# Pairwise products of two samples per matmul, and a memset between gathers, in a recommendation tower

## The diff under test

- `gram` takes two samples per matmul: 64 columns of weights (two samples of 27 features padded to 32), 54 moving columns. Two output strips of 64 partitions and four PSUM banks take the place of four strips and two banks. Each matmul also makes the products between its two samples, which nobody reads. The samples are reordered on the host so that the blocks come out in order.
- The block transposes become four, each over 32 partitions, for every tile; the last tile is no longer split.
- `gram(t+1)` is one piece ahead of the second half of layer 1 of tile t. Gathered groups from 8 on are turned through the one bank `ps_z`, and later than before.
- `w2`, `zz` and the dense weights move to other buffers; `xt` is padded to 32 features, with the pads zeroed by VectorE.
- GpSimd zeroes an unread tile of 128x256 after every gather.

```diff
-AFTER_LOOKUP = [[], [], [], [0], [1], [2], [3], [4], [5], [6, 7], [8], []]
-IN_GRAM = [9]
+AFTER_LOOKUP = [[], [], [], [0], [1], [2], [3], [4], [5], [6], [7], []]
+IN_GRAM = [8]
-BEFORE_GRAM = [[], [], []]
-AFTER_LAYER2 = [[10, 11, 12], [13, 14, 15], []]
+BEFORE_GRAM = [[], [], [15]]
+AFTER_GRAM = [[9, 10], [12, 13], []]
+AFTER_LAYER2 = [[11], [14], []]
...
+        def rows_bank(g):
+
+            return ps_gram[:, g % 2, :] if g < EARLY_GROUPS else ps_z[:, 0, :]
...
                         bass.IndirectOffsetOnAxis(ids_sb[:, t, f:f + 1], 0),
                     ).then_inc(group_landed[g], 16)
+
+                    if paced:
+                        pool.wait_ge(unread_written, paced)
+                    paced += 1
+                    pool.memset(unread[:, :], 0.0).then_inc(unread_written, 1)
...
-                for s in range(SPB):
-                    for j in range(P // NPAD):
-                        b = t * P + j * NPAD + half * SPB + s
-                        x = xt[:, b // RUN, :, b % RUN]
-                        last = pe.matmul(ps_gram[j * NPAD:j * NPAD + N, half, s * N:(s + 1) * N], x, x,
+                for s in range(NPAD):
+                    for j in range(2):
+                        q = (t * P + 2 * NPAD * j) // RUN + s // RUN * 2
+                        last = pe.matmul(ps_gram[2 * NPAD * j:2 * NPAD * (j + 1), s // SPB, s % SPB * 2 * N:(s % SPB + 1) * 2 * N],
+                                         xt_rows[:, q * NPAD:(q + 2) * NPAD, s % RUN], xt[:, q:q + 2, 0:N, s % RUN],
                                          start=True, stop=True)
...
                 layer1_pairs(t, 0)
                 for g in BEFORE_GRAM[t]:
-                    turn_group(g)
-                gram(t + 1, 0)
+                    turn_group(g, t + 1)
+                gram(t + 1)
+                for g in AFTER_GRAM[t]:
+                    turn_group(g, t + 1)
                 layer1_pairs(t, 1)
-                gram(t + 1, 1)
                 for half in range(2):
                     layer2(t, half)
                 for g in AFTER_LAYER2[t]:
-                    turn_group(g)
+                    turn_group(g, t + 1)
...
-            dve.memset(ps_gram[:, :, 0:SPB * N], 0.0).then_inc(gram_zeroed, 1)
+            dve.memset(xt[:, :, N:, :], 0.0).then_inc(pads_zeroed, 1)
...
-                blocks = ps_gram[:, :, 0:SPB * N].rearrange("p k (s m) -> p m k s", m=N)
-                if t < TILES - 1:
-                    dve.transpose(zz[:, 0:N, :], blocks).then_inc(blocks_turned, 1)
-                    dve.wait_ge(blocks_turned, t + 1)
-                else:
-
-                    dve.transpose(zz[:, 0:FIRST_ROWS, :], blocks[:, 0:FIRST_ROWS]).then_inc(blocks_turned, 1)
-                    dve.transpose(zz[:, FIRST_ROWS:N, :], blocks[:, FIRST_ROWS:N]).then_inc(blocks_turned, 1)
-                    dve.wait_ge(blocks_turned, t + 2)
+                blocks = ps_gram[:, :, 0:SPB * 2 * N].rearrange("p k (s i m) -> p i m k s", i=2, m=N)
+                for j in range(P // NPAD):
+                    rows = slice(j * NPAD, (j + 1) * NPAD)
+                    last = dve.transpose(zz[rows, 0:N, :], blocks[rows, j % 2])
+                last.then_inc(blocks_turned, 1)
+                dve.wait_ge(blocks_turned, t + 1)
```

More of the change, by code:

```diff
@@ L62 @@
 UNIT_RING = 2
+NU = len(UNITS)
 IDROW_RING = 3
@@ L93 @@
 assert sum(GROUP_SIZES) == len(SOURCES)
-AFTER_LOOKUP = [[], [], [], [0], [1], [2], [3], [4], [5], [6, 7], [8], []]
-IN_GRAM = [9]
+AFTER_LOOKUP = [[], [], [], [0], [1], [2], [3], [4], [5], [6], [7], []]
+IN_GRAM = [8]
 IN_GAP = []
-BEFORE_GRAM = [[], [], []]
-AFTER_LAYER2 = [[10, 11, 12], [13, 14, 15], []]
+BEFORE_GRAM = [[], [], [15]]
+AFTER_GRAM = [[9, 10], [12, 13], []]
+AFTER_LAYER2 = [[11], [14], []]
 ORDER = sum(AFTER_LOOKUP, []) + IN_GRAM + IN_GAP
 for _t in range(TILES - 1):
-    ORDER += BEFORE_GRAM[_t] + AFTER_LAYER2[_t]
+    ORDER += BEFORE_GRAM[_t] + AFTER_GRAM[_t] + AFTER_LAYER2[_t]
+TURNED_BEFORE_Z = [len(sum(AFTER_LOOKUP, []) + IN_GRAM + IN_GAP)]
+for _t in range(TILES - 1):
+    TURNED_BEFORE_Z.append(TURNED_BEFORE_Z[-1] + len(BEFORE_GRAM[_t] + AFTER_GRAM[_t] + AFTER_LAYER2[_t]))
 assert ORDER == list(range(len(GROUPS)))
@@ L108 @@
 WARM_UP = 13
+EARLY_GROUPS = sum(len(groups) for groups in AFTER_LOOKUP)
+POSITIONS = np.arange(B).reshape(B // (2 * NPAD), 2, NPAD // RUN, RUN).transpose(0, 2, 1, 3).ravel()
 HIGH, LOW = PARTS = range(2)
@@ L127 @@
 FIRST_COPIES = sum(at < P for _, _, at in TRIANGLE)
-FIRST_ROWS = FIRST_COPIES * TRI
 BY_VECTOR = len(TRIANGLE) - 2
@@ L152, in packed_w1, with build @@
     return np.ascontiguousarray(np.stack(chunks, axis=1))
-def build(nc, dense_by_column, ids, ids_by_table, tables, w1, w2, columns, identity, out):
+def build(nc, dense_by_column, dense_by_position, ids, ids_by_table, tables, w1, w2, columns, identity, out):
     with ExitStack() as ctx:
@@ L165, in build @@
         row_id = sb("row_id", [P, ROW_COLUMNS], F32)
-        distance = sb("distance", [VP, 2, B], F32)
+        distance = sb("distance", [P, 2, B], F32)
         first_abs = sb("first_abs", [P, 1], F32)
@@ L172, in build @@
         rows_sb = sb("rows_sb", [P, ROWS_RING, len(GATHERED), D], F32)
-        xt = sb("xt", [P, B // RUN, N, RUN], F32)
+        xt = sb("xt", [P, B // RUN, NPAD, RUN], F32)
+        xt_rows = xt[:, :, :, :].rearrange("p q n r -> p (q n) r")
         table_sb = sb("table_sb", [P, TABLE_RING, CH * D], F32)
@@ L177, in build @@
         onehot = sb("onehot", [VP, UNIT_RING, SLOTS, B], F32R)
-        zz = table_sb[:, 0, 0:(N + 1) * NPAD].rearrange("p (m n) -> p m n", n=NPAD)
+        w1_dense = [idrow[:, u % IDROW_RING, :, :].bitcast(F32).rearrange("p i b -> p (i b)") for u in (NU - 3, NU - 2)]
+        zz = distance[:, :, :].rearrange("p i b -> p (i b)")[:, 0:(N + 1) * NPAD].rearrange("p (m n) -> p m n", n=NPAD)
+        w2_sb = table_sb[:, 0, 0:M1 * H2].rearrange("p (m n) -> p m n", n=H2)
         z = table_sb[:, 1, 0:ZC * P]
@@ L185, in build @@
         h2 = table_sb[:, 3, 0:TILES * H2].rearrange("p (t m b) -> p t m b", t=TILES, m=M2)
-        w1_sb = sb("w1_sb", [P, ZC + 2, H1], F32)
+        w1_sb = sb("w1_sb", [P, ZC, H1], F32)
         w1d = sb("w1d", [P, H1], F32)
-        w2_sb = sb("w2_sb", [P, M1, H2], F32)
+        dense_at = w1d
         columns_sb = sb("columns_sb", [P, M1 + 2 * M2], F32)
@@ L198, in build @@
         ps_a = bank("ps_a", 2)
-        ps_rows = bank("ps_rows", 2)
-        ps_gram = bank("ps_gram", 2)
+        ps_gram = bank("ps_gram", 4)
         ps_z = bank("ps_z")
         ps_h2 = bank("ps_h2")
-        SPB = NPAD // 2
+        SPB = NPAD // 4
+        def rows_bank(g):
+            return ps_gram[:, g % 2, :] if g < EARLY_GROUPS else ps_z[:, 0, :]
         ids_landed = sem("ids_landed")
@@ L209, in build @@
         dense_landed = sem("dense_landed")
+        dense_at_landed = sem("dense_at_landed")
+        w1_dense_landed = sem("w1_dense_landed")
         w1_landed = sem("w1_landed")
@@ L215, in build @@
         zeros_ready = sem("zeros_ready")
-        gram_zeroed = sem("gram_zeroed")
+        pads_zeroed = sem("pads_zeroed")
         w1d_summed = sem("w1d_summed")
@@ L255, in z_bank @@
         def z_bank(t, c):
-            return ps_rows[:, 0, :] if t == TILES - 1 and c == 0 else ps_z[:, 0, :]
+            return ps_h2[:, 0, BANK - P:] if t == TILES - 1 and c == 0 else ps_z[:, 0, c * P:(c + 1) * P]
         def h2_block(t, m):
-            return ps_rows[:, 1, 0:P] if t == TILES - 1 and m == M2 - 1 else ps_h2[:, 0, m * P:(m + 1) * P]
+            return ps_gram[:, 3, 0:P] if t == TILES - 1 and m == M2 - 1 else ps_h2[:, 0, m * P:(m + 1) * P]
         def y_row(t):
@@ L275, in load_first_table @@
             queue.dma_start(table_sb[a:b, 0, 0:n], rows[a:b, :]).then_inc(table_landed[0], 16)
+        unread = sb("unread", [P, 256], F32)
+        unread_written = sem("unread_written")
         block = ctx.enter_context(nc.Block())
@@ L301, in _ @@
                 load_table(h)
-            sp.dma_start(dense_sb[:, :], dense_by_column).then_inc(dense_landed, 16)
+            sp.dma_start(dense_at[:, :], dense_by_position).then_inc(dense_at_landed, 16)
             sp.dma_start(ident_sb[:, :], identity).then_inc(ident_landed, 16)
@@ L305, in _ @@
                 load_table(h)
-            sp.dma_start(w1_sb[:, :, :], w1).then_inc(w1_landed, 16)
+            sp.dma_start(dense_sb[:, :], dense_by_column).then_inc(dense_landed, 16)
+            sp.dma_start(w1_sb[:, :, :], w1[:, 0:ZC, :]).then_inc(w1_landed, 16)
+            for i, u in enumerate((NU - 3, NU - 2)):
+                sp.wait_ge(onehot_ready, BEFORE_UNIT[u] + COMPARED[u])
+                sp.wait_ge(distance_ready, u + 1)
+                sp.dma_start(w1_dense[i], w1[:, ZC + i, :]).then_inc(w1_dense_landed, 16)
+            sp.wait_ge(part_ready[LOW], 2 * ((NOH - 1) // TABLE_RING * TABLE_RING + 1))
             sp.dma_start(w2_sb[:, :, :], w2).then_inc(layers_landed, 16)
@@ L322, in _ @@
```

(80 more changed lines are left out.)

## The program it belongs to

```python
e = jnp.stack([tbl_0[ids[:, 0]], ..., tbl_25[ids[:, 25]]], axis=1)      # 512 x 26 x 128
combined = jnp.concatenate([dense[:, None, :], e], axis=1)              # 512 x 27 x 128
inter = jnp.einsum('bnd,bmd->bnm', combined, combined)[:, TRIU_I, TRIU_J]
h = jnp.concatenate([dense, inter, dense], axis=1)                      # 512 x 607
h = jnp.maximum(h @ W_top1 + b_top1, 0.0)                               # 512
h = jnp.maximum(h @ W_top2 + b_top2, 0.0)                               # 256
y = h @ W_top3                                                          # 1
```

## Where the time went without the edit

| | |
|---|---|
| time, median of three | 111.4 us (111.3 to 111.69) |
| the profiled execution | 111.73 us, span 109.9 us |
| PE busy | 102.1 us, 93% of the span |
| DVE busy | 57.8 us, 53% |
| ACT busy | 50.7 us, 46% |
| POOL busy | 58.2 us, 53% |
| gathers (L328) | 57.6 us busy in 56, 1029 ns each |
| products (L389) | 16.5 us busy in 1024 records |
| granted clock of TensorE | full in all slices |

### Profiler output for the unedited kernel

The page is one execution under the profiler, slowest core; times in us unless marked ns, Lnnn a source line. Parts: engine busy times, 40 slices in busy tenths (PEclk is TensorE's granted clock), DMA queues, the critical chain, the costliest instruction groups (busy, mean ns, idle before and its releaser), DMA issues.

```text
span 109.9 us, 3511 instructions
## 1 busy us (share of the span) xinstructions
PE 102.1 (93%) x1525; PEld 85.0 (77%) x1525; DVE 57.8 (53%) x124; ACT 50.7 (46%) x104; POOL 58.2 (53%) x64
## 2 busy tenths in 40 slices
PE   5999989999999999999986989998999979999991
PEld 2366558688888888888985879997899969997970
DVE  3799999999999986997000510035002700151020
ACT  3737993994993973975402032005420172005530
POOL 2587777777777777877777677776300000000000
PEclk9999999999999999999999999999999999999999
DMA  4899999999999999951222111221200000000000
GB/s 79 272 278 276 235 261 255 231 248 248 237 238 237 235 233 297 368 211 51 58 66 55 52 49 54 69 55 49 54 6 0 6 0 0 6 6 0 6 0 1
DMA packets 5535, 13.96 MB, mean 127 GB/s; under 512 B 1712, under 2 KB 2100, under 8 KB 5392
## 3 DMA queue, kind: packets, MB, share of 16 engines
q1 hardware_dynamic: 3558, 9.88, 35.0%
q0 software_dynamic: 1792, 3.67, 13.2%
q10 hardware_dynamic: 170, 0.18, 0.9%
HBM read 13.73 MB, written 0.00 MB: 125 GB/s over the span
## 4 chain that ended last, share of the span: by engine, by line
PE 76%; DVE 11%; ACT 5%; issue 3%; DMA 2%; DVEq 0%; ACTq 0%
PE ps_a L354 35%; PE ps_gram L389 15%; PE ps_a L427 11%; DVE onehot L543 9%; PE ps_h L443 5%; PE ps_rows L368 5%; DVE part_sb L552 3%; DMA idrow<-ids_by_table 2%; PE ps_a L416 2%; ACT table_sb L673 2%; PE ps_h L457 1%; ACT xt L635 1%; ACT table_sb L654 1%; PE ps_h L470 1%; PE ps_rows L457 1%
## 5 line engine op out<-in xcount | busy, mean ns | idle before, releaser
L328 POOL DMA_INDIRECT rows_sb<-tbl,ids_sb x56 | 57.6, 1029 | 19.1 <-issue 16.8
L354 PE MATMUL ps_a<-onehot,part_sb 125*128 125x512 f32 (+2 forms) x212 | 49.8, 386 | 0.7 <-DVE part_sb L552 0.5
L354 PEld LDWEIGHTS ps_a<-onehot,part_sb 125*128 125x128 f32 x212 | 37.3, 188 | 9.9 <-DVE part_sb L552 2.1
L543 DVE TENSOR_SCALAR onehot<-idrow,row_id 125x1024 fp32r<-125x1024 int16 (+1 forms) x51 | 31.5, 673 | 2.7 <-DMA idrow<-ids_by_table 1.6
L389 PE MATMUL ps_gram<-xt 128*27 128x27 f32 x1024 | 16.5, 228 | 1.6 <-issue 1.6
L593 DVE TENSOR_SCALAR table_sb<-ps_a,columns_sb 128x128 f32<-128x128 f32 x8 | 2.4, 347 | 28.9 <-PE ps_a L427 28.9
L389 PEld LDWEIGHTS ps_gram<-xt 128*27 128x27 f32 x1024 | 15.4, 150 | 2.8 <-issue 2.0
L552 DVE TENSOR_TENSOR part_sb<-table_sb,part_sb 125x512 fp32r<-125x512 f32 (+1 forms) x24 | 16.1, 693 | 1.2 <-ACT part_sb L607 1.2
L628 ACT COPY xt<-ps_a 128x512 f32<-128x512 f32 (+2 forms) x13 | 7.2, 554 | 17.4 <-PE ps_a L354 17.4
L607 ACT CAST part_sb<-table_sb 125x1024 fp32r<-125x1024 f32 (+2 forms) x13 | 13.0, 1006 | 2.9 <-DMA table_sb<-tbl 2.9
L427 PE MATMUL ps_a<-table_sb,w_sb 128*128 128x128 f32 x96 | 12.9, 283 | 0.3
(11 more groups left out here) (35 smaller groups left out, 36.9 us busy)
## 6 DMA issues: line engine op xcount, KB each, us to landing
table_sb<-tbl SPq DMA_DIRECT2D x11, 448.0 KB
idrow<-ids_by_table SPq DMA_DIRECT2D x5, 256.0 KB, 9.1
w_sb<-w SPq DMA_DIRECT2D x1, 1280.0 KB, 12.5
rows_sb<-tbl,ids_sb POOLq DMA_INDIRECT x56, 6.9
table_sb<-tbl SPq DMA_DIRECT2D x1, 560.0 KB
table_sb<-tbl SPq DMA_DIRECT2D x10, 52.0 KB
w_sb<-w SPq DMA_DIRECT2D x1, 512.0 KB, 11.8
dense_sb<-dense_by_column SPq DMA_DIRECT2D x1, 256.0 KB, 9.6
```

The source lines that it names most:

```text
L328: pool.indirect_dma_start(rows_sb[:, t % ROWS_RING, GATHERED.index(f), :], None, tables[f], bass.IndirectOffsetOnAxis(ids_sb[:, t, f:f + 1 ...
L354: last = pe.matmul(ps_a[:, (h + piece) % 2, a:b], parts_sb[part][:, w, c * D:(c + 1) * D], unit_onehot(u, c)[:, member, a:b], start=(part ...
L543: dve.tensor_scalar(unit_onehot(u, c), idrow[0:VP, w, 0:n, :], row_id[0:VP, first + c:first + c + 1], None, ALU.is_equal).then_inc(onehot_ ...
```

## Timing with the edit

The edit cost 29.6% of the run time.

The changed kernel takes 146.8 us (144.01 to 149.82 in ten runs) against 111.76 us by the medians. It is slower by 35 us, beyond the range. The ratio is 1.2962, with a 95% interval of 1.2838 to 1.3085; it compares only the fast runs of each kernel (of the changed one 143.96 to 145.96 us), so it is smaller than 146.8 / 111.76.

The account below looks back on a forecast made before the run. The prediction took GpSimd's gathers with memsets to bound the last tile: 102.5 us landing, 1.1 turn and copy, 3.2 product, 6.8 to z, 9.4 to the end, 123 us span, about 123.5; it forecast 122.5 us, range 114 to 131.

Parts of the forecast that it names:

- the path: GpSimd's gathers, each followed by a memset, set when tile 3's products start; last landing near 102.5 us, turn and copy 1.1.
- the sum: Landing 102.5, turn and copy 1.1, product 3.2, 6.8 to z, 9.4 to the end: 123 us of span, about 123.5 us.
- the way to the first transpose of `z`: From the end of the last product to the first transpose of z: 6.8 us expected, 3.0 before the change.
- The product: Products with twice the columns and two strips: 25 ns a record, 3.2 us a tile against 3.9, a small gain.
- The transposes: Four VectorE transposes over 32 partitions priced like one over 128 each: 4.3 us against 1.08, not covered by layer 2.
- The gathers: On GpSimd, memsets use up about 17 us of slack; last gather starts at 100 us and lands near 102.5.
- A memset: The 128x256 memset after each gather on GpSimd costs 0.42 us, estimated from another engine's rate.

## Afterwards

### Why the prediction was wrong in size, though not in sign

**Main cause.** Slower was right; by how much was not. The step that failed is the path: the forecast let the gathers of GpSimd set the start of the last tile's products, at 103.6 us, and added the dearer products and transposes behind it for that one tile. In the trace these products start at 122.4 us, set by TensorE's own chain, which pays for them in each of four tiles: the products of a tile take 7.9 us instead of about 4, and the four transposes leave TensorE waiting and its granted clock down. The span was 147.8 us and the sum 123; of these 24.8 us the start of the last products makes 18.8, the products themselves 4.7 (7.9 against 3.2), the way to the first transpose of `z` 0.1 and the rest 1.2.

Put back alone, one transpose over 128 partitions gave 133.5 us, one sample a matmul 138.1, and no memset 142.1: 12.1, 6.9 and 3.4 us less by the ratios to the kernel before. All three together gave 123.75 (21.4 less). Splitting the products into halves again gave 120.8, against 111.5 for the kernel before on the same chip. The traces say the same without the early part, whose length varies: from the first product to the end they take 54.5 us before the change and 85.4 after it, 72.6 with one transpose, 76.1 with one sample a matmul, and 85.3 without the memset.

**The product (forecast 25 ns a record, 3.2 us a tile).** This is the term that was furthest off. Doubling the columns and halving the strips was expected to cost less than it saved in records. Measured were 62 ns, 7.9 us.
| weight by moving columns | strips | us for records | ns a record | ns a record and strip |
|---|---|---|---|---|
| 27 x 27 (before) | 4 | 1.97 to 2.18 for 128 | 15.4 to 17.0 | 62 to 68 |
| 32 x 27 | 4 | 2.12 to 2.26 for 128 | 16.6 to 17.7 | 66 to 71 |
| 27 x 54 | 4 | 6.91 for 256 | 27.0 | 108 |
| 32 x 54 | 4 | 6.95 for 256 | 27.1 | 109 |
| 64 x 27 | 2 | 7.88 for 128 | 61.6 | 123 |
| 64 x 54 (changed) | 2 | 7.92 for 128 | 61.9 | 124 |
| 64 x 64 | 2 | 7.93 for 128 | 62.0 | 124 |
| 64 x 54, one strip after the other | 2 in turn | 15.17 for 128 | 118.5 | 119 |

So a matmul that holds two samples takes twice as long in its strip as one that holds one, and there are half as many strips: a sample, two records before and one after, went from 31 to 34 ns (2 x 15.4 to 2 x 17.0) to 62 ns. With the 64 weight columns of a sample pair side by side in memory the products still took 6.58 us a tile, 51 ns a record; moving columns side by side were not tried, so how much of the slow rate is due to the 16 bytes stays open. The strips' independence is what the Trainium skill states (TensorEngine Tiling (Array Packing), "Key Properties": different tiles can load weights and multiply in parallel); the last row agrees, 15.17 us where alternating strips took 7.9.

**The transposes (forecast 4.3 us for four, 6.8 us from the last product to the turn of z).** Right: each took 1.077 us over 32 partitions against 1.083 over 128, 4.35 us in a row, and from the end of the last product (130.3 us) to that turn (137.2 us) went 6.9 us. The Trainium skill bears on it (VectorE: DVE Perf Modes, "Why `tensor_reduce` can't reduce along partition axis": work streams along the free dimension, each partition a lane of its own), and these two numbers agree. What the forecast left out is that the same exposure recurs in the tiles between, where TensorE waited 2.94 us, and that its granted clock then stood at 0.50, the 1.2 GHz level: the twelve layer-1 records behind took 2.93 us instead of about 1.6, so that one tile lost over 4 us to its transposes. Those waits and the low clock behind them were both gone with a single transpose, and the tile period fell from 21.3 to 17.0 us.

**The gathers (forecast: the last one lands near 102.5 us, and the last tile waits for it).** Wrong. A memset took 0.38 us on the mean, near the 0.42 forecast, but the pause ahead of a gather shrank from 0.30 to 0.17 us, so that the last gather began at 93.35 and not at 100 us. And the chain it was to hold up came much later: the last group was turned at 121 us. The memset cost time only early, where TensorE waited 3.5 us for the sixth group (1.8 to 2.7 in the other traces with the memset) and VectorE's compares went from 673 to 763 ns; with the memset out the compares took 671 ns and the first product began at 55.3 us again instead of 62.4.

**The form of the sum.** By taking the gather stream as the longer chain and adding one tile's product and tail behind it, the sum counted the slower tiles only once. The trace adds them up: the interval from tile 1 to tile 2 grew from 12.1 to 21.3 us. Either error alone would have done less: with 7.9 us for the last products and the gathers in charge, the sum gives a span of 128 us; with the forecast's 3.2 us in all four tiles, the trace's span less 4 x 4.7 us is 129, an estimate. Together they made 147.8. A chain that is forecast to be hidden has to be summed as well, all tiles of it, before it is dropped. Two small things in the sum: it came to 123.5 us where 122.5 was forecast, and it allowed 0.5 us over the span where the profiled execution before shows 1.8 (111.73 against 109.9).

**What stays open.** With one sample a matmul TensorE pauses inside the 256 short records of a tile: 0.7 to 1.3 us a tile with that part alone put back, 0.9 to 1.4 us in each of tiles 1 to 3 and 3.7 us in tile 0 with all three put back. The profile names no releaser for them. Of the 9 us that remain with the products in halves as well, the wider weights, the pauses in tile 0 and the single bank for late groups are seen in the trace; their shares were not measured by themselves.

### What to carry to other kernels

Price a small f32 matmul in output strips, its columns 16 bytes apart as here, by the larger of its weight and moving columns, divided by the strips that work side by side: packing two samples into one matmul doubles the first and halves the second, and the halved record count does not pay for it. Four transposes on VectorE over 32 partitions cost four times one over 128 (4.35 against 1.08 us), and where TensorE has to wait for them, the records behind the wait may cost nearly twice (2.93 against 1.60 us). Before a forecast rests on one long chain, add up the other one over all repetitions.

### What the runs showed of the hardware that was not expected

The rate in the strips does not follow the granted clock. These windows of the kernel after (us, busy time and records seen in the window, among them those that only reach into it, granted clock) show four stretches:

```profile
96.92:99.80 2.88, 2.88 (x14) 0.50 0.00 0
122.40:123.40 1.00, 1.00 (x17) 0.50 0.00 0
124.40:125.40 1.00, 1.00 (x22) 0.50 0.07 16
128.40:129.40 1.00, 1.00 (x21) 1.00 0.00 0
```

In the last two the products pass at 22 and 21 records a microsecond, at 0.50 and at 1.00 alike, while the first, a layer's records at 0.50, runs at about half its pace at full clock.

Weight columns 16 bytes apart are dear: 128 of them took 237 ns a record against about 133 for the layers' weights side by side, and 64 side by side in each of two strips took 51 ns instead of 62.

Short records in a long row do not keep coming: 256 of 32 by 27 columns at 17 ns each were broken by pauses of 0.7 to 2.1 us in all nine tiles that had them in three traces. Halves of 128 with layer work between them were not, and neither were 256 records of 27 ns. (Before the change one half of 128 in tile 0, with only a group turned ahead of it, was: 1.25 us.) The pauses have fixed places: behind records 226, 179, 243 and 175 of tiles 0 to 3 with one sample a matmul alone and with all three parts put back, where tile 0 has one more behind record 98, 128 records earlier. The profile also lists a queue for instructions, with 12 packets (0.20 MB) in the traces of the kernels with 1024 such records and 8 (0.13 MB) in that of the changed kernel with 512. Fetching of instructions would fit both; it was not tried, and the cause is not shown.
